# First attention of a two-layer kernel: the first query unit's scores placed behind three blocks of the next unit's maxima instead of ten, four query projections moved between its steps, their low parts computed on GpSimd

## The chip, the cores and the metric

The kernel runs on one core of one Trainium2 chip. The metric is the time of one execution in device microseconds (us). Engines are named as the profile names them: PE is TensorE (PEld its weight loads), DVE is VectorE, ACT is ScalarE, POOL is GpSimd, SP is SyncE.

## The reference, cut to what matters

Two transformer layers follow each other; the change lies in the attention of the first. It has 1024 tokens of width 256, 32 query heads and 8 key heads of width 8, no mask:

```python
q = (X @ Wq).reshape(B, S, N_HEADS, HEAD_DIM).transpose(0, 2, 1, 3)
k = (X @ Wk).reshape(B, S, N_KV_HEADS, HEAD_DIM).transpose(0, 2, 1, 3)
v = (X @ Wv).reshape(B, S, N_KV_HEADS, HEAD_DIM).transpose(0, 2, 1, 3)
k = jnp.repeat(k, num_groups, axis=1)
v = jnp.repeat(v, num_groups, axis=1)
scores = jnp.einsum('bhqd,bhkd->bhqk', q, k) / np.sqrt(HEAD_DIM)
weights = jax.nn.softmax(scores, axis=-1)
out = jnp.einsum('bhqk,bhkd->bhqd', weights, v)
```

Around it stand an adaptive layer norm, a mixture of 16 experts, four further attentions with biases and a second mixture of 64 experts. None of that is touched.

## The kernel before, in words

Matrix products run on PE in a rounded 32-bit format, so an operand that needs full precision is kept as a high part (the rounded value) and a low part (what rounding left), and a product is three products (`three_parts`, L401).

**Projections, called jobs.** `JOBS` (L542) lists ten of them: five 64-column tiles of weights (tile 4 holds the keys, tiles 0 to 3 the queries of two key heads each) times two halves of the tokens. A job is six matmuls into one PSUM bank. The weights stand twice in it, so rows 0 to 63 and rows 64 to 127 of the bank hold the same numbers. ACT rounds the bank into `hi` (`keep_hi`, L807), and DVE makes `qT` of it (`join`, L879): rows 0 to 63 the rounded value, rows 64 to 127 the low part.

**Units.** The attention is cut into 16 units: a key head (4 query heads) and half of the queries. A unit needs the largest score of each query first, and then takes the scores a second time.

- *Maxima.* 32 blocks per unit, each one matmul of 512 columns (`max_blocks`, L691). Blocks go to DVE in tiles of two and of one by turns (banks 4 and 5, and bank 6), and DVE reduces each tile (`find_max`, L888). So there are two buffers: PE may issue a tile only when DVE has finished the tile before the last. Behind a unit's last tile `split_max` (L899) turns the maxima into an operand for PE.
- *Scores.* `spread_q_max` (L680) builds the queries with the maxima in them (`qb`), and eight steps follow, one for each 128 keys. A step has two score pairs (`scores`, L707; PSUM banks 0 and 1 or 2 and 3 by turns), whose exponentials ACT takes (L869), and, two steps late, the product of exponentials and values (`values`, L719). Between the pairs PE issues the maxima of the following units, four blocks per step on average.

Each engine's order is written out by hand with the same tables for all of them. PE and DVE take everything in that order. The *lead* (L746) is what comes ahead of unit 0's scores: in it PE issues the first 42 blocks of maxima (32 of unit 0 and `LEAD = 10` of unit 1), with the values' projection, the keys and six jobs between them, at the places that `AT_KEYS` and `AT_JOB` give (after tile number 8, 10, 14, 16, 20 and 22). The first four jobs run ahead of it. The two score buffers are taken by turns by everything that is not a maximum: jobs, keys, spread queries and score pairs (`s_take`, L549); whoever takes one waits until ACT has emptied it, and after a job also until DVE has joined it.

GpSimd spreads the keys of each key head (L953) and splits the output weights behind the second head's keys.

Of the kernel before, what the change touches and what calls it, by code (L numbers as in the profile page):

```python
# [7 lines left out]
F32 = mybir.dt.float32  # L8
# [487 lines left out]
def attention0_heads(nc, chip, att, norm, T_BANKS, M_BANKS):  # L496
# [4 lines left out]
    UNITS, STEPS = KV_HEADS * NH, NJ  # L501
    LEAD = 10
    KREPS = att.KREPS
# [8 lines left out]
    with ExitStack() as ctx:  # L512
# [11 lines left out]
        rinv = chip.sb("ac_ri", [P, 2, 4, GQ], ctx=ctx)  # L524
        (score_full, score_free, max_full, max_free, m_ready, pv_mm, o_out, zeroed, job_done, order_sem) = (
            chip.sem("ac_" + s) for s in ("sful", "sfre", "mful", "mfre", "mrdy", "pv", "out", "zero", "job", "ord"))
# [14 lines left out]

        JOBS = [(t, half) for t in (4, 0, 1, 2, 3) for half in range(NH)]  # L542
        AT_Q, AT_V, AT_V_TURNED = 0, 2, 6
        AT_KEYS, AT_JOB = {4: 1, 12: 2, 18: 3}, {8: 4, 10: 5, 14: 6, 16: 7, 20: 8, 22: 9}
        s_place = {}
# [3 lines left out]
        def s_take(key):  # L549
            n = len(s_place)  # L550
            s_place[key] = n, n % 2, s_last[n % 2], s_job[n % 2]
            s_last[n % 2] = n + 1
            s_job[n % 2] = key[1] + 1 if key[0] == "job" else 0

        for k in range(2 * NH):
            s_take(("job", k))
        s_take(("rep", 0))
        s_take(("qa", 0))
        for i in range(max(AT_JOB) + 1):
            if i == AT_Q:  # L560
                s_take(("qa", 1))
            if i == AT_V:
                s_take(("v", 0))
            if i == AT_V_TURNED:
                s_take(("v turned", 0))
            if i in AT_KEYS:
                s_take(("rep", AT_KEYS[i]))
            if i in AT_JOB:
                s_take(("job", AT_JOB[i]))
        s_take(("qb", 0))  # L570
        for u in range(UNITS):
            for kt in range(STEPS):
                if kt == REP_STEP and u % NH == 0 and KREPS <= u // NH + 3 < KV_HEADS:
# [41 lines left out]
        def exps_done(u, kt):  # L615

            return s_place[u, kt, 1][0] + 1

        @block.tensor
        def _(pe):  # L620
# [15 lines left out]

            def job(k):
                t, half = JOBS[k]
                cols = slice(half * HALF, (half + 1) * HALF)
                three_parts(ps[:, s_bank(("job", k)), :], nc,  # L640
                            lambda k: wd[0][:, k, t, :, :], lambda k: wd[1][:, k, t, :, :],
                            lambda k: chip.h_hi[:, k, cols], lambda k: chip.h_lo[:, k, cols],
                            range(NC)).then_inc(score_full, 1)

            def values_weights():
                bank = s_bank(("v", 0))
                for half in range(NH):
                    cols = slice(half * HALF, (half + 1) * HALF)
                    last = three_parts(ps[0:KV_HEADS * DH, bank + half, :], nc,
                                       lambda k: wvp[0][:, k, :], lambda k: wvp[1][:, k, :],  # L650
                                       lambda k: chip.h_hi[:, k, cols], lambda k: chip.h_lo[:, k, cols], range(NC))
                last.then_inc(score_full, 1)

# [19 lines left out]
            def spread_q(u):  # L673
                g, qh = group_of(u)
                pe.wait_ge(job_done, NH + (g // 2) * NH + qh + 1)
# [119 lines left out]
        def _(act):  # L795
# [80 lines left out]
        def _(dve):  # L876
# [49 lines left out]
            dve.wait_ge(zeroed, 1)  # L926
            for k in range(2 * NH):
# [1490 lines left out]
```

## Time and profile before

| | |
|---|---|
| median of 3 runs | 1134.89 us (1134.11 to 1135.84) |
| profiled execution, its own time | 1133.51 us |
| span of the profile | 1131.7 us |
| PE busy | 1057.2 us, 93% |
| DVE busy | 798.1 us, 71% |
| ACT busy | 602.4 us, 53% |
| GpSimd busy | 214.4 us, 19% |

The profiled execution is 1.4 us under the median, and its span 1.8 us under its own time. A busy PE in this profile is not PE at its peak, since the ends of matmuls are modelled. Times inside the profile count from the start of the span. The first attention takes from about 30 to about 430 us of it; the lead ends, and unit 0's scores begin, near 79 us, and unit 1's near 104 us.

### The profile page before, as it was taken

Reading aid. Unit: us, or ns where it says so; the run is one execution under the profiler, and the core shown is the slowest. Engines: PE = TensorE matmul, PEld = TensorE weight load, DVE = VectorE, ACT = ScalarE, POOL = GpSimd, SP = SyncE. Lnnn points to the kernel's source line nnn. Section 1 sums busy time; section 2 is a strip of 40 time slices with the busy share of each in tenths; the row PEclk is TensorE's granted clock in tenths of the full one; section 3 lists DMA queues with packets and bytes.
Section 4 is the critical chain, followed back from the end, with each engine's and each line's share of the span. In section 5 each row is a group of like instructions: output and inputs, shape, how many; then the busy total and the mean of one; then the engine's idle time right before and its main releaser. Section 6 shows DMA issues by size and latency. Waiting matters only on the chain. (4 is left out here: it accounts for less than half of the span.)

```text
span 1131.7 us, 15447 instructions
## 1 busy us (share of the span) xinstructions
PE 1057.2 (93%) x5504; PEld 706.3 (62%) x5504; DVE 798.1 (71%) x1230; ACT 602.4 (53%) x831; POOL 214.4 (19%) x166
## 2 busy tenths in 40 slices
PE   7889899999999999899999899999999998999997
PEld 6443333333333333577887688888888776888886
DVE  6588888888888883546666776474745766777766
ACT  2337777777677777342222364353534346666664
POOL 4300101001010100234455000000000513444430
PEclk8889999999999999999999899999999999999999
DMA  4000000000000000313323000000000104544442
GB/s 142 0 1 1 1 1 1 1 1 1 1 1 1 1 1 1 113 51 142 108 97 103 26 17 20 1 19 0 0 0 0 51 25 104 148 141 143 143 121 65
DMA packets 27656, 50.73 MB, mean 45 GB/s; under 512 B 7216, under 2 KB 14128, under 8 KB 27600
## 3 DMA queue, kind: packets, MB, share of 16 engines
q1 hardware_dynamic: 27600, 49.99, 14.6%
q8 instruction: 34, 0.56, 0.2%
q14 instruction: 22, 0.18, 0.1%
HBM read 48.61 MB, written 1.38 MB: 44 GB/s over the span
## 5 line engine op out<-in xcount | busy, mean ns | idle before, releaser
L894 DVE TENSOR_REDUCE ac_mxp<-ps 128x2 f32<-128x1024 f32 (+1 forms) x337 | 311.0, 963 | 55.9 <-PE ps L703 55.7
L869 ACT ACTIVATE ac_p<-ps 128x1024 f32<-128x1024 f32 x256 | 248.2, 1024 | 72.3 <-PE ps L714 68.8
L703 PE MATMUL ps<-a_kk,ac_qa 64*128 64x512 f32 x512 | 163.3, 475 | 36.3 <-DVE ac_mxp L894 31.3
L703 PEld LDWEIGHTS ps<-a_kk,ac_qa 64*128 64x128 f32 x512 | 68.1, 187 | 150.8 <-DVE ac_mxp L894 120.7
L714 PE MATMUL ps<-ac_qb,a_kk 64*128 64x512 f32 x512 | 136.2, 436 | 3.0 <-ACT ac_p L869 1.4
L728 PE MATMUL ps<-ac_p,a_vall 128*32 128x512 f32 x1024 | 137.0, 608 | 0.1
L1460 DVE TENSOR_TENSOR e_hl<-e_hf,e_hh 128x512 fp32r<-128x512 f32 x96 | 103.7, 1118 | 43.1 <-ACT e_hh L1618 42.5
L1720 DVE TENSOR_TENSOR e_hf<-e_t,e_cwb 128x512 f32<-128x512 f32 x96 | 86.3, 926 | 9.3 <-POOL e_hl L1460 9.0
L955 POOL CAST a_kk<-a_krep 32x1024 fp32r<-32x1024 f32 x32 | 33.1, 1034 | 310.3 <-ACT ac_p L869 290.7
L714 PEld LDWEIGHTS ps<-ac_qb,a_kk 64*128 64x128 f32 x512 | 62.6, 187 | 25.1 <-ACT ac_p L869 11.0
L1602 ACT ACTIVATE a_out<-ps 128x512 f32<-128x512 f32 x68 | 40.7, 598 | 60.4 <-PE ps L407 59.1
L1602 ACT ACTIVATE e_a<-ps 128x512 f32<-128x512 f32 x34 | 20.3, 597 | 94.6 <-PE ps L407 94.6
L1618 ACT ACTIVATE e_hh<-e_hf 128x512 fp32r<-128x512 f32 x96 | 55.6, 621 | 25.5 <-DVE e_hf L1720 23.6
L1348 POOL MEMSET e_zero<- 128x1 f32 x2 | 0.2, 98 | 335.3 <-PE ps L407 239.6
L2105 ACT ACTIVATE b_pth<-ps 128x1024 fp32r<-128x1024 f32 x32 | 32.9, 1028 | 50.2 <-PE ps L1997 50.2
L1502 PE MATMUL ps<-e_hh,b_qkh 128*128 128x512 f32 x136 | 54.0, 397 | 2.6 <-ACT e_hh L1618 2.6
L1707 DVE TENSOR_TENSOR e_t<-e_a,ps 128x512 f32<-128x512 f32 x34 | 23.4, 688 | 46.7 <-PE ps L407 32.6
L407 PE MATMUL ps<-h_hi,e_wh 128*128 128x512 f32 x136 | 54.1, 398 | 1.7 <-PEq L1034 1.6
L407 PE MATMUL ps<-h_hi,b_qkh 128*128 128x512 f32 x136 | 54.4, 400 | 0.3 <-PEq L1878 0.3
L407 PE MATMUL ps<-h_lo,b_qkh 128*128 128x512 f32 x136 | 54.3, 399 | 0.0
L407 PE MATMUL ps<-h_hi,b_qkl 128*128 128x512 f32 x136 | 54.1, 398 | 0.0
L1336 POOL TENSOR_TENSOR b_qkl<-e_raw,b_qkh 128x512 fp32r<-128x512 f32 x34 | 53.5, 1575 | 2.7
(259 smaller groups left out, 2148.6 us busy)
## 6 DMA issues: line engine op xcount, KB each, us to landing
e_cwb<-e_cwd SPq DMA_DIRECT2D x64, 256.0 KB, 3.8
e_raw<-in_experts SPq DMA_DIRECT2D x34, 256.0 KB, 2.6
e_cwb<-e_cwd SPq DMA_DIRECT2D x16, 512.0 KB
e_raw<-in_experts SPq DMA_DIRECT2D x17, 384.0 KB, 3.0
mo_w<-in_wmod SPq DMA_DIRECT2D x2, 1536.0 KB, 7.7
x_tok<-in_x SPq DMA_DIRECT2D x2, 512.0 KB, 4.7
out_x<-a_out SPq DMA_DIRECT2D x4, 256.0 KB, 2.3
a_out<-in_rep_k SPq DMA_DIRECT2D x1, 512.0 KB, 8.8
```

The source lines that it names most:

```text
L407: last = nc.tensor.matmul(pe_out, w(k), m(k), start=(opens and i == 0), stop=(closes and i == n - 1))
L703: last = nc.tensor.matmul(ps[:, bank + i, :], qa[rows, u % 2, j * P:(j + 1) * P], kk[g % 2][rows, h, half * HALF:(half + 1) * HALF], start ...
L714: last = nc.tensor.matmul(ps[:, bank + tile, :], kk[group_of(u)[0] % 2][rows, head_of(pair, tile), kt * P:(kt + 1) * P], qb[rows, u % 2, : ...
L728: last = nc.tensor.matmul(ps[h * QUAD:(h + 1) * QUAD, PVB, :], vall[:, group_of(u)[0], kt, :], probs[:, step % SLOTS, h, :], start=(kt == ...
L869: nc.scalar.activation(probs[:, step % SLOTS, pair::2, :], ps[:, bank:bank + 2, :], ACT.Exp, scale=SCALE).then_inc(score_free, 1)
L894: nc.vector.tensor_reduce(flat[:, p:p + size], ps[:, bank:bank + size, :], AX.X, ALU.max)\
L1336: nc.gpsimd.tensor_tensor(w_lo[:], raw[:], w_hi[:].bitcast(F32), ALU.subtract).then_inc(self.w_split, 1)
L1460: op(hl[:, ring, :], source, hh[:, ring, :].bitcast(F32), ALU.subtract).then_inc(hl_done, 1)
L1502: return nc.tensor.matmul(chip.ps[:, c * NH + half, :], w[slot][:, WUP + c * P:WUP + (c + 1) * P], h[:, ring, :], start=opens, stop=closes ...
L1602: nc.scalar.activation(a[:, parity, :], chip.ps[:, bank, :], ACT.Silu if gated else ACT.Relu)\
L1618: nc.scalar.activation(hh[:, ring, :], source, ACT.Copy).then_inc(hh_done, 1)
L1720: nc.vector.tensor_tensor(hf[:, ring, :], t[:, t_slot, half, :], cwb[:, cw_slot, half, :], ALU.mult)\
```

## The change

`LEAD` becomes 3 for unit 0: its scores start behind 35 blocks of maxima, and the lead grows back to 10 over the unit's eight steps (39 blocks of maxima in it instead of 32). Only jobs 4 and 5 stay in the lead, one tile later each. Jobs 6 to 9 stand at the head of steps 1, 3, 5 and 7 of unit 0. The spread keys of heads 2 and 3 come after tiles 20 and 21. For jobs 4 to 9 DVE's `join` is gone: ACT reads the bank three times (rows 64 to 127 rounded into `hi`, the same rows unrounded into a piece of the weights' staging tile, rows 0 to 63 straight into `qT`), and GpSimd subtracts the first from the second. A job's bank is free after the third reading.

```diff
-    LEAD = 10
+    LEAD_FIRST, LEAD = 3, 10
...
+        def raw(k):
+
+            return weights.raw[D // 4:P].rearrange("p k n -> p (k n)")[:, 0:HALF]
...
-        AT_KEYS, AT_JOB = {4: 1, 12: 2, 18: 3}, {8: 4, 10: 5, 14: 6, 16: 7, 20: 8, 22: 9}
+        AT_KEYS = {4: 1, 20: 2, 21: 3}
+        AT_JOB, UNIT_JOB = {9: 4, 14: 5}, {1: 6, 3: 7, 5: 8, 7: 9}
...
-        lead_blocks = m_until(BLOCKS + LEAD)
+        lead_blocks = m_until(BLOCKS + LEAD_FIRST)
...
-                step_blocks[u, kt] = m_until(BLOCKS + LEAD + GQ * (u * STEPS + kt + 1))
+                lead = LEAD if u else LEAD_FIRST + (LEAD - LEAD_FIRST) * (kt + 1) // STEPS
+                step_blocks[u, kt] = m_until(BLOCKS + lead + GQ * (u * STEPS + kt + 1))
...
+        def job_of(eng, k):
+
+            if k < FIRST_JOBS:
+                eng.wait_ge(job_done, k + 1)
+            else:
+                eng.wait_ge(job_low, k - FIRST_JOBS + 1)
...
+                    if u == 0 and kt in UNIT_JOB:
+                        job(UNIT_JOB[kt])
...
-                    act.wait_ge(job_done, k - 1)
-                nc.scalar.activation(hi[:, k % 2, :], ps[:, SCORE_BANKS[slot], :], ACT.Copy).then_inc(score_free, 1)
+                    job_of(act, k - 2)
+                bank = SCORE_BANKS[slot]
+                if k < FIRST_JOBS:
+                    nc.scalar.activation(hi[:, k % 2, :], ps[:, bank, :], ACT.Copy).then_inc(score_free, 1)
+                    return
+                if k == FIRST_JOBS:
+                    act.wait_ge(weights.w_split, 1)
+                else:
+                    job_of(act, k - 1)
+                t, half = JOBS[k]
+                cols = slice(half * HALF, (half + 1) * HALF)
+                nc.scalar.activation(hi[D // 4:P, k % 2, :], ps[D // 4:P, bank, :], ACT.Copy)
+                nc.scalar.activation(raw(k), ps[D // 4:P, bank, :], ACT.Copy)
+                nc.scalar.activation(qT[0:D // 4, t, cols], ps[0:D // 4, bank, :], ACT.Copy).then_inc(score_free, 1)
...
-            for i, x in enumerate(lead_blocks):
+            for x in lead_blocks:
                 find_max(x)
-                if i in AT_JOB:
-                    join(AT_JOB[i])
...
+            def low(k):
+
+                t, half = JOBS[k]
+                pool.wait_ge(score_free, s_place["job", k][0] + 1)
+                nc.gpsimd.tensor_tensor(qT[D // 4:P, t, half * HALF:(half + 1) * HALF], raw(k),
+                                        hi[D // 4:P, k % 2, :].bitcast(F32), ALU.subtract).then_inc(job_low, 1)
+
             pool.wait_ge(att.zeroed, 3)
             for g in range(KV_HEADS):
+                if g == 2:
+                    pool.wait_ge(att.kk_done, 2 * GQ)
+                    for k in range(FIRST_JOBS, len(JOBS)):
+                        low(k)
+                    job_of(pool, len(JOBS) - 1)
```

Three places show how the instructions stand.

PE in the lead, before: `a_kk,ac_qa` are maxima (one matmul is one block), the `ap_wd` rows are a job's six matmuls.

```order
L703 MATMUL ps<-a_kk,ac_qa 128x512 x3
L407 MATMUL ps<-h_hi,ap_wd 128x512
L407 MATMUL ps<-h_lo,ap_wd 128x512
L407 MATMUL ps<-h_hi,ap_wd 128x512 x2
L407 MATMUL ps<-h_lo,ap_wd 128x512
L407 MATMUL ps<-h_hi,ap_wd 128x512
L703 MATMUL ps<-a_kk,ac_qa 128x512 x3
```

PE at unit 0's steps 4 and 5 in the change, with job 8: `ac_p,a_vall` is the product of exponentials and values, `ac_qb,a_kk` are score pairs, and the last two rows are unit 1's `spread_q_max`.

```order
L749 MATMUL ps<-ac_p,a_vall 32x512 x4
L407 MATMUL ps<-h_hi,ap_wd 128x512
L407 MATMUL ps<-h_lo,ap_wd 128x512
L407 MATMUL ps<-h_hi,ap_wd 128x512 x2
L407 MATMUL ps<-h_lo,ap_wd 128x512
L407 MATMUL ps<-h_hi,ap_wd 128x512
L724 MATMUL ps<-a_kk,ac_qa 128x512
L735 MATMUL ps<-ac_qb,a_kk 128x512 x2
L724 MATMUL ps<-a_kk,ac_qa 128x512 x2
L735 MATMUL ps<-ac_qb,a_kk 128x512 x2
L724 MATMUL ps<-a_kk,ac_qa 128x512 x2
L749 MATMUL ps<-ac_p,a_vall 32x512 x4
```

In the lead a job stood between two tiles of maxima alone; now jobs 6 to 9 stand between one step's maxima and the next step's, and jobs 7 to 9 directly behind the four matmuls of `values`.

PE where unit 1's `spread_q_max` (the rows `a_qT,a_repq_r` and `ac_m`) follows step 5 of unit 0, before:

```order
L703 MATMUL ps<-a_kk,ac_qa 128x512
L714 MATMUL ps<-ac_qb,a_kk 128x512 x2
L703 MATMUL ps<-a_kk,ac_qa 128x512
L714 MATMUL ps<-ac_qb,a_kk 128x512 x2
L703 MATMUL ps<-a_kk,ac_qa 128x512 x3
L728 MATMUL ps<-ac_p,a_vall 32x512 x4
L684 MATMUL ps<-a_qT,a_repq_r 128x512
L687 MATMUL ps<-a_id_r,ac_m 128x128 x4
```

Unit 1's last block was the second of these five maxima matmuls, and three more (of unit 2) came behind it; in the change it is the last of the step's five, and `spread_q_max` follows it with only `values` between.

ACT in unit 0 of the change, steps 0 to 3 (`ap_hi`, `ap_w` and `a_qT` are a job's three readings, `ac_p` the exponentials of one score pair); before, eight rows of `ac_p` and one of `ac_qa` stood here:

```order
L907 ACTIVATE ac_p<-ps 128x2x512 x2
L847 ACTIVATE ap_hi<-ps 64x512
L848 ACTIVATE ap_w<-ps 64x512
L849 ACTIVATE a_qT<-ps 64x512
L907 ACTIVATE ac_p<-ps 128x2x512 x4
L847 ACTIVATE ap_hi<-ps 64x512
L848 ACTIVATE ap_w<-ps 64x512
L849 ACTIVATE a_qT<-ps 64x512
L823 ACTIVATE ac_qa<-ps 128x512
```

A job's three readings stand ahead of its own step's exponentials.

## Rows read from the trace of the kernel before

**Rows 1.** The page: busy us, share of the span, instructions.

```profile
PE 1057.2 (93%) x5504; PEld 706.3 (62%) x5504; DVE 798.1 (71%) x1230; ACT 602.4 (53%) x831; POOL 214.4 (19%) x166
```

**Rows 2.** Waits from 80 to 420 us: who waited for whom, us, times, longest.

```profile
PEld ps L703 <- DVE ac_mxp L894: 103.8, 142, 1.1
...
DVE ac_mxp L894 <- PE ps L703: 46.2, 101, 2.0
```

**Rows 3.** Windows: lead, unit 0, unit 1; length, then busy us by engine, PEclk.

```profile
48.90:79.60 30.70, 24.91 (x92) 13.28 (x91) 26.77 (x34) 8.72 (x12) 6.03 (x6) 0.93 0.00 1
79.60:104.25 24.65, 23.49 (x120) 10.31 (x122) 20.07 (x25) 16.82 (x18) 0.00 (x0) 0.80 0.00 1
104.25:127.94 23.69, 21.66 (x140) 8.93 (x138) 20.37 (x26) 17.09 (x19) 0.31 (x1) 1.00 0.00 1
```

**Rows 4.** Timeline, unit 1: start, us, engine, line, operation, [idle before <-releaser].

```profile
105.53 0.50 PE L703 MATMUL ps<-a_kk,ac_qa 64*128 64x512 f32 x2 [0.63 <-DVE ac_mxp L894]
...
105.96 1.06 PE L728 MATMUL ps<-ac_p,a_vall 128*32 128x512 f32 x8
...
106.96 0.50 PE L703 MATMUL ps<-a_kk,ac_qa 64*128 64x512 f32 x1
...
107.50 1.82 DVE L894 TENSOR_REDUCE ac_mxp<-ps 128x1 f32<-128x512 f32 x2 [0.20 <-PE ps L703]
```

**Rows 5.** Timeline, lead: job 6, the tile behind it, ACT, DVE's join.

```profile
60.73 0.50 PE L407 MATMUL ps<-h_hi,ap_wd 128*128 128x512 f32 x1
...
62.31 0.73 PE L703 MATMUL ps<-a_kk,ac_qa 64*128 64x512 f32 x3
...
62.42 0.60 ACT L813 ACTIVATE ap_hi<-ps 128x512 fp32r<-128x512 f32 x1 [2.20 <-PE ps L407]
...
63.05 0.75 DVE L883 SCALAR_TENSOR_TENSOR a_qT<-ap_hi,ap_lane,ps 128x512 fp32r<-128x512 f32 x1 [0.98 <-ACT ap_hi L813]
63.72 0.68 DVE L894 TENSOR_REDUCE ac_mxp<-ps 128x1 f32<-128x512 f32 x1
```

**Rows 6.** Lines by form: joins in the lead, then ACT readings and a GpSimd subtraction.

```profile
L883 DVE SCALAR_TENSOR_TENSOR a_qT<-ap_hi,ap_lane,ps 128x512 fp32r<-128x512 f32 x6 | 4.5, 745 | 3.6 <-ACT ap_hi L813 3.6
...
L828 ACT ACTIVATE ac_p<-ps 64x1024 f32<-64x1024 f32 x1 | 1.0, 1018 | 6.4 <-PE ps L407 6.4
...
L869 ACT ACTIVATE ac_p<-ps 128x1024 f32<-128x1024 f32 x30 | 29.2, 1024 | 8.6 <-PE ps L714 8.2
...
L983 POOL TENSOR_TENSOR ao_wl<-ao_hf,ao_wh 128x512 fp32r<-128x512 f32 x1 | 1.3, 1282 | 0.1
```

**Rows 7.** Timeline: unit 1's last maxima, `split_max`, and `spread_q_max` behind it.

```profile
96.54 0.19 DVE L903 TENSOR_REDUCE ac_nm<-ac_mxp 128x16 f32<-128x32 f32 x1
...
97.08 1.81 DVE L894 TENSOR_REDUCE ac_mxp<-ps 128x1 f32<-128x512 f32 x2
97.99 0.50 PE L684 MATMUL ps<-a_qT,a_repq_r 128*128 128x512 f32 x1
...
98.82 0.49 PE L703 MATMUL ps<-a_kk,ac_qa 64*128 64x512 f32 x1
```

**Rows 8.** Windows of 4 us, as in rows 3: PEclk is the sixth column.

```profile
74.00:78.00 4.00, 2.12 (x7) 0.74 (x6) 3.74 (x6) 0.44 (x1) 0.00 (x0) 1.00 0.00 0
78.00:82.00 4.00, 3.85 (x17) 2.37 (x17) 3.50 (x5) 2.06 (x3) 0.00 (x0) 0.62 0.00 0
...
86.00:90.00 4.00, 4.00 (x17) 1.07 (x15) 1.97 (x3) 1.87 (x3) 0.00 (x0) 0.60 0.00 0
```

**Rows 9.** Timeline: job 8 and a tile of two, both at the lower clock.

```profile
68.40 0.53 PE L407 MATMUL ps<-h_hi,ap_wd 128*128 128x512 f32 x1
...
70.99 1.22 PE L703 MATMUL ps<-a_kk,ac_qa 64*128 64x512 f32 x3
...
83.07 0.80 PE L703 MATMUL ps<-a_kk,ac_qa 64*128 64x512 f32 x2 [0.17 <-DVE ac_mxp L894]
...
83.91 1.82 DVE L894 TENSOR_REDUCE ac_mxp<-ps 128x2 f32<-128x1024 f32 x2 [0.30 <-PE ps L703]
```

More of the change, by code:

```diff
@@ L524, in attention0_heads @@
         rinv = chip.sb("ac_ri", [P, 2, 4, GQ], ctx=ctx)
-        (score_full, score_free, max_full, max_free, m_ready, pv_mm, o_out, zeroed, job_done, order_sem) = (
-            chip.sem("ac_" + s) for s in ("sful", "sfre", "mful", "mfre", "mrdy", "pv", "out", "zero", "job", "ord"))
+        (score_full, score_free, max_full, max_free, m_ready, pv_mm, o_out, zeroed, job_done, job_low, order_sem) = (
+            chip.sem("ac_" + s) for s in ("sful", "sfre", "mful", "mfre", "mrdy", "pv", "out", "zero", "job", "jlow", "ord"))
         vT = probs[0:KV_HEADS * DH, SLOTS - 1, 0:2, :]
+        def raw(k):
+            return weights.raw[D // 4:P].rearrange("p k n -> p (k n)")[:, 0:HALF]
         m4q = m4[:].rearrange("p u q (h r) -> p u q h r", h=GQ)
@@ L552, in s_take @@
             s_last[n % 2] = n + 1
-            s_job[n % 2] = key[1] + 1 if key[0] == "job" else 0
-        for k in range(2 * NH):
+            s_job[n % 2] = key[1] + 1 if key[0] == "job" and key[1] < FIRST_JOBS else 0
+        for k in range(FIRST_JOBS):
             s_take(("job", k))
@@ L558, in attention0_heads @@
         s_take(("qa", 0))
-        for i in range(max(AT_JOB) + 1):
+        for i in range(max(AT_KEYS) + 1):
             if i == AT_Q:
@@ L572, in attention0_heads @@
             for kt in range(STEPS):
+                if u == 0 and kt in UNIT_JOB:
+                    s_take(("job", UNIT_JOB[kt]))
                 if kt == REP_STEP and u % NH == 0 and KREPS <= u // NH + 3 < KV_HEADS:
@@ L635, in m_bank, with job, values_weights @@
                 return MAX_BANKS[n % 2]
-            def job(k):
+            def job(k, first=0, last=NC):
                 t, half = JOBS[k]
                 cols = slice(half * HALF, (half + 1) * HALF)
[L640 to L652, printed above, removed]
+                bank = s_bank(("job", k)) if first == 0 else SCORE_BANKS[s_place["job", k][1]]
+                mm = three_parts(ps[:, bank, :], nc,
+                                 lambda k: wd[0][:, k, t, :, :], lambda k: wd[1][:, k, t, :, :],
+                                 lambda k: chip.h_hi[:, k, cols], lambda k: chip.h_lo[:, k, cols],
+                                 range(first, last), opens=(first == 0), closes=(last == NC))
+                if last == NC:
+                    mm.then_inc(score_full, 1)
+            def values_weights(half):
+                bank = SCORE_BANKS[s_place["v", 0][1]] if half else s_bank(("v", 0))
+                cols = slice(half * HALF, (half + 1) * HALF)
+                last = three_parts(ps[0:KV_HEADS * DH, bank + half, :], nc,
+                                   lambda k: wvp[0][:, k, :], lambda k: wvp[1][:, k, :],
+                                   lambda k: chip.h_hi[:, k, cols], lambda k: chip.h_lo[:, k, cols], range(NC))
+                if half:
+                    last.then_inc(score_full, 1)
             def values_turned():
@@ L674, in spread_q @@
                 g, qh = group_of(u)
-                pe.wait_ge(job_done, NH + (g // 2) * NH + qh + 1)
+                job_of(pe, NH + (g // 2) * NH + qh)
                 nc.tensor.matmul(ps[:, s_bank(("qa", u)), :], repq_r[:, g % 2, :],
@@ L741, in _ @@
             pe.wait_ge(weights.w_split, 1)
-            for k in range(2 * NH):
+            for k in range(FIRST_JOBS):
                 job(k)
@@ L750, in _ @@
                 if i == AT_V:
-                    values_weights()
+                    for half in range(NH):
+                        values_weights(half)
                 if i == AT_V_TURNED:
@@ L761, in _ @@
                 for kt in range(STEPS):
+                    if u == 0 and kt in UNIT_JOB:
+                        job(UNIT_JOB[kt])
                     if kt == turn_step(u) and u:
@@ L811, in keep_hi @@
                 if k >= 2:
-                    act.wait_ge(job_done, k - 1)
-                nc.scalar.activation(hi[:, k % 2, :], ps[:, SCORE_BANKS[slot], :], ACT.Copy).then_inc(score_free, 1)
+                    job_of(act, k - 2)
[8 more added lines that the diff above has]
+                t, half = JOBS[k]
+                cols = slice(half * HALF, (half + 1) * HALF)
+                nc.scalar.activation(hi[D // 4:P, k % 2, :], ps[D // 4:P, bank, :], ACT.Copy)
+                nc.scalar.activation(raw(k), ps[D // 4:P, bank, :], ACT.Copy)
+                nc.scalar.activation(qT[0:D // 4, t, cols], ps[0:D // 4, bank, :], ACT.Copy).then_inc(score_free, 1)
             def keep_keys(g):
@@ L837, in _ @@
             chip.warm_up(ACT.Exp)
-            for k in range(2 * NH):
+            for k in range(FIRST_JOBS):
                 keep_hi(k)
@@ L841, in _ @@
             keep_q(qa, "qa", 0)
-            for i in range(max(AT_JOB) + 1):
+            for i in range(max(AT_KEYS) + 1):
                 if i == AT_Q:
@@ L856, in _ @@
                     step = u * STEPS + kt
+                    if u == 0 and kt in UNIT_JOB:
+                        keep_hi(UNIT_JOB[kt])
                     if kt == REP_STEP and ("rep", u // NH + 3) in s_place and u % NH == 0 and u // NH + 3 >= KREPS:
@@ L926, in _ @@
             dve.wait_ge(zeroed, 1)
-            for k in range(2 * NH):
+            for k in range(FIRST_JOBS):
                 join(k)
-            for i, x in enumerate(lead_blocks):
+            for x in lead_blocks:
                 find_max(x)
-                if i in AT_JOB:
-                    join(AT_JOB[i])
             for u in range(UNITS):
```

1 line of the change is left out of this document (added).

## The prediction

> **What bounds the kernel now.** I read the busy shares first, then the waits of the first attention, then its stretches, then single instructions. PE is busy for 93% of the span and DVE for 71% [rows 1], but the change touches only some 55 us of it, so the shares decide little. In the attention the waits [rows 2] show two engines that hold each other: PE's weight loads for maxima stand 103.8 us for DVE, and DVE stands 46.2 us for maxima from PE. The reader is to see that neither alone is the bound: two buffers of maxima lie between them, and who comes late there sets the pace.
>
> The windows [rows 3] cut out what changes. Common to both kernels is 48.90 us, where DVE goes on behind the values' projection; the first reduction of unit 1's steps is at 104.25. In these 55.35 us DVE works 26.77 + 20.07 = 46.84 and stands 3.93 in the lead and 4.58 in unit 0, 8.51 together. From unit 1 on the order of every engine is the same again, with the same lead, so a shift at that point should arrive at the end whole. I therefore keep DVE's account over this stretch: work removed, standing removed, standing added.
>
> **The rule of the standing.** Unit 1 [rows 4] gives it. At 105.53 DVE has freed a buffer and PE issues a tile; DVE still holds two tiles, one block and two blocks, worth 1.82 us. PE needs 0.43 to get to the values (105.96), 1.00 for them (106.96 is the next tile), and DVE starts on that tile 0.54 later (107.50): 0.43 + 1.00 + 0.54 = 1.97 against 1.82, and DVE stood 0.20. PE's turn is just as long as DVE's stock, so whatever is put into PE's turn is paid in full.
>
> **Removed.** Six joins leave DVE, 745 ns each [rows 6]. In the queue a join takes 0.67 (63.05, next reduction 63.72 [rows 5]): 6 x 0.67 = 4.0 off the work, which leaves 42.8. DVE stood 3.6 before these joins [rows 6], of 3.93 in the lead; that goes too.
>
> **The lead, after.** A job takes PE from its start to the next tile 62.31 - 60.73 = 1.58 [rows 5]. In the lead there are no values, so DVE's stock nearly covers it: laying out tile by tile with the release, 0.43, 1.58 and 0.54 gives 0.79 of standing at job 4 and 0.77 at job 5, 1.6 together. After that DVE runs through, and `spread_q_max` of unit 0 starts near 67.7 instead of 78.03. Some 10 us are gone from the lead, but 7 blocks of maxima (4.3 us of DVE) and four jobs of it only move.
>
> **Unit 0, after.** Where a job stands behind the values, PE's turn is 0.43 + 1.00 + 1.58 + 0.54 = 3.55 against 1.82: DVE stands 1.75. So it is at steps 5 and 7 (1.76, 1.77). Step 1 has no values yet but waits a little for the exponential that frees the bank: 1.06. Step 3 has also the spread of unit 2's queries (0.42) behind the job: 2.19. Sum 6.8.
>
> Then the bank. ACT's three readings: 64 partitions cost what 128 do (1018 and 1024 ns for 1024 columns [rows 6]), so each is a full 0.60 [rows 5], and 1.6 in a row, since following activations overlap by about 0.1. The bank is free 1.69 + 1.6 + 0.06 = 3.35 after the job's start. The score pair that takes it next stands in PE's order, and the maxima behind it with it. At steps 1, 5 and 7 two tiles are already ahead of that pair and DVE loses 0.31, 0.20, 0.17; at step 3 the spread queries shift the turns, the first pair gets the job's bank, only one tile is ahead, and DVE loses 1.1. Sum 1.8.
>
> Then unit 1's maxima. Before, three blocks were queued behind its last one, so DVE went on at 97.08 while PE did `spread_q_max` (97.99 to 98.82) [rows 7]. In the change the last block is the step's last tile. PE finishes the values and waits for `split_max` (96.54 to 97.17); then spread 0.83 and tile 0.54 with DVE empty: 0.06 + 0.83 + 0.54 = 1.4. The small gaps of the other steps and of unit 1's first tile make 1.5.
>
> Standing after: 1.6 + 6.8 + 1.8 + 1.4 + 1.5 = 13.1, plus work 42.8: 55.9 against 55.35. With PE at its full clock the change would cost **+0.5**. The four jobs move from a place where they cost 0.67 + 0.6 each to one where they cost about 2, and that uses up what the joins give.
>
> **The clock.** From 74 to 78 us PE was busy 2.12 of 4 us, with tiles alone, and in the next 4 us the granted clock was 0.62, that is, half speed from 79 on (2.4 to 1.2 GHz); at 86 to 90 it was 0.60 and came back at 89, behind the first dense values [rows 8]. The lead of the change has PE at such tiles alone from about 55.5 to 59 and from 61 to 67, around job 5. So I expect half speed at the start of unit 0, and perhaps at job 5. At half speed a job takes 70.99 - 68.40 = 2.59 instead of 1.58 and a tile 0.84 instead of 0.54 (83.07 to 83.91) [rows 9]. Job 6 (+1.0), a tile (+0.3) and the spread (+0.5) come to +1.8; job 5, half likely, +0.6 of 1.1. The dense job 6 should bring the clock back. Before pays for its own half speed already in the 4.58.
>
> The Trainium skill, TensorE: Matmul & The Clock Gate, section "Part 1: The HAM clock gate", says the throttled state is the default, that activity releases it and that an idle stretch brings it back. By that rule a lead with less for PE to do starts unit 0 slow, as the rows do; without it the sum would stay at +0.5.
>
> Sum: +0.5 + 1.8 + 0.6 = **+2.9**, taken as 3.
>
> **Edits that cost nothing.** ACT gets 12 more readings, 7.2 us at most; in unit 0 four jobs add 4 x 1.6 = 6.4 to 16.8 busy of 24.65 [rows 3], and the unit gets longer. ACT has room; what the readings delay is counted with the bank. GpSimd's subtractions are not in the trace for 64 rows; the nearest is 1282 ns for 128 [rows 6], the lower bound zero. I take 1.3. Nobody waits for them but ACT at the next job, two steps (5 us or more) later, since there is one staging tile; and unit 4's queries, two units later. The cover is gone only above some 3 us each.
>
> The Trainium skill, GPSIMD Engine Reference, section "3. Performance versus the Vector engine", speaks against the change: elementwise work belongs on DVE, GpSimd takes about twice as long. The trace agrees in kind, 1282 against 745 ns. On the path, that would be 6 x 0.5 = +3.2; off it, nothing, which is what I take.
>
> **Rivals.**
> - *The jobs hide in unit 0 as they did in the lead* (faster). PE does stand for DVE in unit 1, 0.63 before the tile at 105.53 [rows 4]. If each job costs DVE 0.64 there, as on average in the lead, standing is 1.6 + 2.6 + 4.6 + 1.4 = 10.2, and with 42.8 it makes 53.0: -2.3, 1132.6 us. Against it: that wait lies ahead of the tile, the job behind it. It decides if DVE stands under 1.2 at a job step. Chance 0.18.
> - *The clock holds* through the jobs: +0.5, 1135.4 us. For it: the fall before came only after some 4 us of tiles alone. Chance 0.22.
> - *Half speed stays* until step 3's job: job 7 +1.0, the values before it +0.9 and all of job 5: 1140.3 us (+5.4). For it: the clock took 10 us to come back in unit 0 before. Chance 0.15.
> - *GpSimd's subtraction holds the next job* (the change would do its work at another engine's price): needs over 3 us each; counted within the last.
> - My forecast: +3. Chance 0.45.
>
> **How the numbers follow.** The profiled execution took 1133.5, 1.4 under the median; the difference is put on the median of the runs, 1134.9 + 3 = **1137.9 us**. A change under 0.2% (2.3 us) can hardly be told from none. My layout may be wrong by 1.5 us. Of the forecast four fifths lie above +2.3, of the case with full clock one fifth below zero: slower 0.36 + 0.15 = 0.51, same 0.09 + 0.17 + 0.07 = 0.33, faster 0.11 + 0.05 = 0.16. The range takes in the slow case and most of the way to the fast one: 1133.0 to 1141.5.
>
> **What would show it.** Unit 0's first `spread_q_max` near 67.7 to 69 us; the unit then 36 to 39 us long instead of 25.7; DVE standing 1.5 to 2.2 before the maxima behind jobs 7, 8 and 9; score pairs waiting for `a_qT` of ACT at steps 1, 3, 5, 7; PE waiting for the last of the three `split_max` instructions at step 6; granted clock of half near 66 to 74. Units 1 to 15 of the same length as before (23.7). The prediction is wrong if DVE's standing between 48.9 us and unit 1 comes out under 11, or if the later units change.

## The result, and the profile after

The changed kernel takes 1142.48 us (median of 4 runs, 1141.44 to 1147.17), the kernel before 1134.50 (4 runs beside them): ratio 1.0080, 95% interval 1.0058 to 1.0103. The forecast was 1137.9 with a range up to 1141.5: the direction was right, the median lies above the range, and +8.0 stands against +3. The profiled execution took 1141.44 us, with a span of 1139.6.

The page and the waits of the whole attention say little more than before [rows 1, 2]: DVE stands 6.1 us longer for maxima, in three waits less.

```profile
PE 1058.6 (93%) x5504; PEld 706.7 (62%) x5504; DVE 793.6 (70%) x1224; ACT 608.1 (53%) x843; POOL 222.2 (19%) x172
```

Waits of the changed kernel from 80 to 420 us: who waited for whom, us, times, longest.

```profile
PEld ps L724 <- DVE ac_mxp L932: 100.8, 138, 1.1
...
DVE ac_mxp L932 <- PE ps L724: 52.3, 98, 3.6
```

The windows that answer to [rows 3] (length, busy us by engine, the sixth column the granted clock) are the lead from the point where DVE goes on behind the values, unit 0 up to the first reduction of unit 1's steps, and unit 1:

```profile
47.18:72.30 25.12, 20.42 (x60) 10.21 (x60) 18.85 (x23) 8.46 (x12) 8.53 (x8) 0.68 0.00 0
72.30:110.95 38.65, 31.50 (x152) 15.42 (x154) 24.60 (x31) 22.89 (x30) 5.11 (x4) 0.90 0.00 1
110.95:134.60 23.65, 21.63 (x140) 8.89 (x138) 20.37 (x26) 17.09 (x19) 0.28 (x1) 1.00 0.00 1
```

The lead is 5.58 us shorter, unit 0 14.00 us longer, unit 1 the same to 0.04. DVE's account (the length of its lead and unit 0 together) is 25.12 + 38.65 = 63.77 us against 55.35: +8.4, which is the whole loss (the spans differ by 7.9). As the prediction said, a shift at this point arrives at the end whole: from unit 3 on the `split_max` of each unit comes 23.7 or 24.9 us behind the last (the final one 23.3), as before.

What stands out is the clock, 0.68 and 0.90. Windows from one change of the clock to the next:

```profile
47.00:56.00 9.00, 6.38 (x32) 3.27 (x29) 8.04 (x10) 4.15 (x6) 6.34 (x7) 1.00 0.00 0
56.00:66.00 10.00, 7.95 (x18) 3.82 (x18) 7.06 (x8) 1.67 (x3) 2.19 (x2) 0.51 0.00 0
66.00:76.50 10.50, 10.44 (x27) 6.15 (x26) 6.26 (x10) 4.76 (x5) 0.00 (x0) 0.50 0.01 2
76.50:83.50 7.00, 4.75 (x25) 1.97 (x27) 5.79 (x7) 5.42 (x7) 1.27 (x1) 0.99 0.00 0
83.50:87.00 3.50, 3.50 (x14) 1.93 (x7) 0.90 (x1) 0.00 (x0) 0.00 (x0) 0.52 0.00 0
87.00:111.00 24.00, 19.12 (x110) 8.51 (x109) 15.44 (x21) 15.53 (x21) 3.83 (x3) 1.00 0.00 1
```

PE ran at half speed (1.2 instead of 2.4 GHz) for 20 us on end, through job 5, the keys, `spread_q_max` and job 6, and once more at job 7. In the second ten of these it was busy 10.44 of 10.50 us while DVE worked 6.26: there PE was the bound. DVE's reductions behind job 5, the second keys, job 6, job 7, step 3's wait for the bank, job 8, unit 1's `spread_q_max` and job 9 (timeline of DVE; the idle time before each in brackets):

```profile
61.53 2.42 DVE L932 TENSOR_REDUCE ac_mxp<-ps 128x1 f32<-128x512 f32 x3 [2.35 <-PE ps L724]
...
70.11 1.23 DVE L932 TENSOR_REDUCE ac_mxp<-ps 128x2 f32<-128x1024 f32 x1 [1.19 <-PE ps L724]
...
77.47 1.82 DVE L932 TENSOR_REDUCE ac_mxp<-ps 128x2 f32<-128x1024 f32 x2 [2.07 <-PE ps L724]
...
88.00 0.69 DVE L932 TENSOR_REDUCE ac_mxp<-ps 128x1 f32<-128x512 f32 x1 [3.60 <-PE ps L724]
89.84 1.23 DVE L932 TENSOR_REDUCE ac_mxp<-ps 128x2 f32<-128x1024 f32 x1 [1.15 <-PE ps L724]
...
96.55 0.69 DVE L932 TENSOR_REDUCE ac_mxp<-ps 128x1 f32<-128x512 f32 x1 [1.77 <-PE ps L724]
...
102.03 0.69 DVE L932 TENSOR_REDUCE ac_mxp<-ps 128x1 f32<-128x512 f32 x1 [1.47 <-PE ps L724]
...
107.45 1.82 DVE L932 TENSOR_REDUCE ac_mxp<-ps 128x1 f32<-128x512 f32 x2 [1.77 <-PE ps L724]
```

Where the clock was full, the waits are the predicted ones: 1.76, 1.77, 1.1 and 1.4 had been worked out, 1.77, 1.77, 1.15 and 1.47 are read. At half clock they are not. One profile shows one execution; over the whole program the granted clock was 0.974 to 0.976 in all four of the change, so the others had about as much of half speed.

### The profile page after: what moved, and what is told of

Read it like the earlier page. It is cut to its first block and busy times, and to the rows that moved or that the text cites. A ratio compares the mean times of both kernels' runs of the same rounds, so it can differ in the third digit from the quotient of the medians.

```text
span 1139.6 us, 15455 instructions
## 1 busy us (share of the span) xinstructions
PE 1058.6 (93%) x5504; PEld 706.7 (62%) x5504; DVE 793.6 (70%) x1224; ACT 608.1 (53%) x843; POOL 222.2 (19%) x172
## 5 line engine op out<-in xcount | busy, mean ns | idle before, releaser
L1666 ACT ACTIVATE e_hh<-e_hf 128x512 fp32r<-128x512 f32 x96 | 55.6, 621 | 25.5 <-DVE e_hf L1768 23.6
```

Of the source, the lines that this page charges most:

```text
L1666: nc.scalar.activation(hh[:, ring, :], source, ACT.Copy).then_inc(hh_done, 1)
```

## The experiments

Theory A: the places of the jobs cost what the sum says, and the rest is PE at 1.2 GHz in the thinned lead and at jobs 5 to 7. Rivals: B, the places make the whole loss and the clock is a side effect; C, ACT's readings and GpSimd's subtractions; D, the short lead itself. "Extra matmuls" write a bank that nobody has filled yet, and their product is overwritten; they only keep PE at work:

```diff
+            def filler(n):
+                for _ in range(n):
+                    nc.tensor.matmul(ps[:, PVB, :], rk_r[:, 0, :], qT[:, 4, 0:HALF], start=True, stop=True)
```

Each ratio is to the kernel before in the same round, whose median was 1133.73 to 1134.68 us:

| run | median, us (runs) | ratio to the kernel before | interval |
|---|---|---|---|
| low parts alone | 1131.60 (12) | 0.9980 | 0.9964 to 0.9997 |
| short lead alone | 1136.70 (10) | 1.0031 | 1.0013 to 1.0048 |
| places alone | 1141.05 (4) | 1.0081 | 1.0049 to 1.0113 |
| change, fed | 1138.85 (8) | 1.0045 | 1.0029 to 1.0061 |
| change, fed lightly | 1141.12 (5) | 1.0060 | 1.0035 to 1.0085 |
| change, fed in its waits | 1137.78 (11) | 1.0030 | 1.0016 to 1.0043 |
| before, fed | 1130.49 (11) | 0.9965 | 0.9953 to 0.9978 |
| fed lightly, one-matmul jobs | 1135.72 (10) | 1.0027 | 1.0010 to 1.0043 |
| fed lightly, one reading | 1136.87 (10) | 1.0015 | 1.0000 to 1.0030 |
| even jobs, unfed | 1130.93 (10) | 0.9970 | 0.9955 to 0.9986 |
| even jobs, fed | 1128.27 (12) | 0.9953 | 0.9938 to 0.9968 |
| even halved jobs, fed | 1128.96 (12) | 0.9957 | 0.9943 to 0.9972 |

### Which part of the change

**Low parts alone** (lead of ten, jobs and keys at their places of before):

```diff
-    LEAD_FIRST, LEAD = 3, 10
+    LEAD_FIRST, LEAD = 10, 10
...
-        AT_JOB, UNIT_JOB = {9: 4, 14: 5}, {1: 6, 3: 7, 5: 8, 7: 9}
+        AT_JOB, UNIT_JOB = {8: 4, 10: 5, 14: 6, 16: 7, 20: 8, 22: 9}, {}
```

> Of the change only the three ACT readings and GpSimd's subtraction for jobs 4 to 9; lead of ten and all places as before. Theories A and B: the six joins (4.0 us) and the standing before them (3.6) leave DVE and about 0.75 per job comes instead, so DVE's account up to unit 1 falls by some 2.9 us: 1131.5 to 1133, with the clock as before. Theory C (the readings and subtractions themselves cost time): 1134.5 or more.

1131.60, faster, if by little: at the old places the readings and subtractions gain on the whole, so C falls there; what the readings cost behind the values is read further below. By DVE's account the run gains 3.5 us. One loss is in it: job 6 stood for its bank, since ACT stood for GpSimd, whose first low part came only behind the split of the output weights. PE's and then ACT's timeline of that place:

```profile
60.35 0.50 PE L407 MATMUL ps<-h_hi,ap_wd 128*128 128x512 f32 x1 [0.78 <-ACT a_qT L849]
```

```profile
58.62 0.59 ACT L847 ACTIVATE ap_hi<-ps 64x512 fp32r<-64x512 f32 x1 [2.41 <-POOL a_qT L987]
```

**Short lead alone** (against the change; keys too at their places of before):

```diff
-        AT_JOB, UNIT_JOB = {9: 4, 14: 5}, {1: 6, 3: 7, 5: 8, 7: 9}
+        AT_JOB, UNIT_JOB = {8: 4, 10: 5, 14: 6, 16: 7, 20: 8, 22: 9}, {}
```

> As e2_lows_only, with unit 0's scores behind 3 blocks of unit 1's maxima instead of 10. Theories A and B: the blocks only move, the wait for unit 1's split_max adds 1.4: 1133 to 1135. Theory D (the small lead itself is the loss, since unit 0's steps then hold 39 blocks): 1138 or more.

1136.70 fell between the two expectations: a lead of three costs by itself, 5.1 us over the low parts alone, where the whole change is 10.9 over them. The clock was half from 75.5 to 86 and from 96 to 106.5, and the wait behind `split_max` fell into the second stretch (2.42 us).

**Places alone** (against the change):

```diff
-    LEAD_FIRST, LEAD = 3, 10
+    LEAD_FIRST, LEAD = 10, 10
```

> The change with the lead of ten left as it was: jobs 6 to 9 in unit 0's steps, lows on GpSimd. Theory A: the lead of maxima without jobs is 4 us longer still and runs at half speed, jobs 6 and 7 too: about the time of the change less the 1.4 of the split_max wait, 1139 to 1142. Theory B: the same. Theory D: 1136 or less.

1141.05, as slow as the whole change: the loss does not need the short lead, so D falls as its cause, and the places of the four jobs carry it. (Over the low parts alone the short lead costs 5.1, the places 9.5, both together 10.9: they do not add.) The clock was half from 57 to 60 and from 64 to 81 here too. So the places could act in two ways, by a longer turn in unit 0 and by a lead that no longer keeps the clock up; the next runs part them.

### The clock

**Change, fed**: in the lead from tile 9 on where there is no job, and ahead of the last tiles of steps 0 to 2.

```diff
+                elif i >= 9:
+                    filler(3 if i % 2 else 1)
...
+                    if u == 0 and kt < 3:
+                        filler(2)
                     for x in blocks[2:]:
```

> The changed kernel with extra matmuls on PE that nobody reads (columns 0 to 511 of the keys' projection into the bank of the values' product, before that product begins): behind the lead's tiles 9 to 22 that have no job, three behind a tile of one block and one behind a tile of two, and two before the last tiles of unit 0's steps 0 to 2. Theory A (half the loss is PE at 1.2 GHz in the thinned lead and at jobs 5, 6 and 7): the granted clock stays at 1.00 from 50 us to the end of unit 0, and the time falls by about 5 us to some 1137. Theory B (the loss is the place of the jobs behind the values, and the waits for their banks; the clock is a side effect): it falls by less than 2 us, to 1140 or more. If the clock stays low in spite of the extra matmuls, the run decides nothing.

1138.85, with the clock at full speed from 46 us on: 3.6 us under the change, between the two expectations. The extra matmuls cost something themselves (reductions in the lead stood 0.35 to 0.63 behind them), so two lighter ways were tried.

**Change, fed lightly**:

```diff
+                elif i >= 9:
+                    filler(2 if i % 2 else 1)
...
+                    if u == 0 and kt < 3:
+                        filler(1)
```

> The change with fewer extra matmuls for PE than in the first fed run (two behind a one-block tile instead of three, one behind a two-block tile, in the lead from tile 9 on; one instead of two in steps 0 to 2 of unit 0). In the first fed run the extra matmuls themselves held the next tile: reductions waited 0.35 and 0.63 by turns in the lead and 1.10 at step 0. Theory A (half the loss is PE at the lower clock): the clock stays at full speed, the delays of the extra matmuls go (about 2 us), so 1136 to 1137 us, 1.5 to 3 above the kernel before, which is the ledger without its clock term (+0.5 to +2). Rival (the extra matmuls bought nothing but their place, or are too few to hold the clock): half clock in unit 0 again and 1139.5 to 1142.5.

1141.12, a miss: the clock held in the lead but fell from 79 to 86, and job 7 cost 3.61 as in the change, where the first fed run has 1.94. Of the rival's two forms this is the second, too few to hold the clock; that feeding buys nothing it does not show. It shows the price of half clock at one step, 1.7 us.

**Change, fed in its waits**: the light feeding in the lead, and in steps 0 to 2 where PE stands anyway:

```diff
+                    if u == 0 and kt < 3:
+                        filler(kt)
                     for x in blocks[0:1]:
...
+                    if u == 0 and kt < 2:
+                        filler(1 + kt)
                     scores(u, kt, 1, 1 - tile)
+                    if u == 0 and kt < 3:
+                        filler(1)
```

> The change once more with extra matmuls, as in the light fed run in the lead, and in steps 0 to 2 of unit 0 put where PE stands for ACT or DVE anyway (ahead of the second score pair of steps 0 and 1, ahead of the first tile of steps 1 and 2, and one ahead of each step's last tile). The two fed runs differ in the clock alone as to jobs 6 and 7: full speed throughout gave 1138.85 with extra matmuls that cost 4.2 in gaps of their own, half speed from 79 to 86 gave 1141.1 with few. Theory A: at full clock the terms of the sum stand as predicted, so work 43.5 plus standing 12.9 and 1 to 2 for the extra matmuls, 57.5 to 58.5 against 55.3 of before: 1136.5 to 1138 us. Rival (the places alone make the whole loss, whatever the clock): 1141 or more even at full clock. If the clock falls again, 1139 to 1142, and the run says nothing of it.

1137.78, as theory A has it, and 4.7 us under the change; over the whole program the granted clock was 0.983 to 0.986 in its 11 runs. Its account, windows and its waits (jobs 5, 6 and 7, bank, job 8, `split_max`, job 9):

```profile
46.91:106.34 59.43, 52.52 (x239) 25.49 (x240) 43.55 (x53) 31.47 (x42) 13.69 (x12) 1.00 0.00 1
56.00:66.00 10.00, 10.00 (x34) 4.89 (x34) 8.40 (x10) 2.35 (x4) 1.96 (x2) 1.00 0.00 0
66.00:76.00 10.00, 9.65 (x41) 5.31 (x41) 6.71 (x10) 6.82 (x10) 0.88 (x1) 1.00 0.01 2
76.00:86.00 10.00, 8.65 (x43) 3.91 (x46) 6.35 (x7) 5.97 (x9) 1.68 (x2) 1.00 0.00 0
```

```profile
59.65 0.69 DVE L945 TENSOR_REDUCE ac_mxp<-ps 128x1 f32<-128x512 f32 x1 [0.79 <-PE ps L724]
...
74.02 1.82 DVE L945 TENSOR_REDUCE ac_mxp<-ps 128x2 f32<-128x1024 f32 x2 [1.53 <-PE ps L724]
...
83.36 0.69 DVE L945 TENSOR_REDUCE ac_mxp<-ps 128x1 f32<-128x512 f32 x1 [2.00 <-PE ps L724]
85.21 1.23 DVE L945 TENSOR_REDUCE ac_mxp<-ps 128x2 f32<-128x1024 f32 x1 [1.16 <-PE ps L724]
...
91.94 0.69 DVE L945 TENSOR_REDUCE ac_mxp<-ps 128x1 f32<-128x512 f32 x1 [1.78 <-PE ps L724]
...
97.42 0.69 DVE L945 TENSOR_REDUCE ac_mxp<-ps 128x1 f32<-128x512 f32 x1 [1.47 <-PE ps L724]
...
102.84 0.69 DVE L945 TENSOR_REDUCE ac_mxp<-ps 128x1 f32<-128x512 f32 x1 [1.77 <-PE ps L724]
```

At full clock job 5 costs 0.79 (2.35 in the change), job 7 2.00 (3.60); everything that the change did at full clock already is the same to 0.01.

**Before, fed**, at the end of the lead and in steps 0 and 1:

```diff
+                elif i >= 23:
+                    filler(2 if i % 2 else 1)
...
+                    if u == 0 and kt < 2:
+                        filler(1)
```

> The kernel before with one or two extra matmuls behind the last tiles of its lead and in steps 0 and 1 of unit 0, nothing else. Before runs at half clock from 79 to 89 and stands 4.58 in unit 0; at full clock units 1 and on stand about 3.3. If the clock costs what theory A says, 1.5 to 3 us less than before: 1131.5 to 1133; a rival that holds PE's clock to be off the path where DVE sets the pace gives 1134 to 1136.

1130.49, more than expected: 4.2 us under the kernel before, though only 1.6 us less in DVE's account (46.02 to 99.81). The profiled execution was itself at half clock from 51 to 54, where the join of job 4 stood 1.85 instead of 1.00; unit 0 alone, 77.22 to 99.81, takes 22.59 us against 24.65, and the wait of 2.01 in it becomes 0.63. The rest of the median lies outside this stretch or in other executions, and no trace here places it: over the whole program the granted clock was 0.975 to 0.985 in the runs of the kernel before, 0.983 to 0.989 in the fed ones. From 79 to 89 us, first before, then before fed (there already 2 to 4 us further on in its work):

```profile
79.00:89.00 10.00, 9.64 (x33) 4.26 (x33) 7.75 (x9) 6.49 (x7) 0.00 (x0) 0.50 0.00 0
```

```profile
79.00:89.00 10.00, 8.64 (x51) 3.56 (x49) 8.87 (x11) 7.46 (x10) 0.00 (x0) 1.00 0.00 0
```

At full clock DVE gets 8.87 us of work done in these ten instead of 7.75. So half clock is no peculiarity of the change: both kernels pay for it, and with both fed the change is still 1137.78 - 1130.49 = 7.3 us behind by the medians, 59.43 - 53.79 = 5.6 by DVE's accounts. Some 2 of these are delays by the extra matmuls: 0.40 and 0.41 in the lead, 0.49 at step 0, and at step 1 what job 6 and the wait behind it have beyond 1.29 (lightly fed) and 0.24 (change). The rest, 3.6 to 5.3, is put down to the places. That does not contradict the +0.5 of the full-clock sum, which was reckoned against a kernel before at its own half clock: with the 1.6 to 4.2 us that feeding takes off that kernel, +0.5 becomes 2.1 to 4.7.

### The turn and the bank

**One-matmul jobs** (on the lightly fed change):

```diff
+                if k >= 6:
+                    nc.tensor.matmul(ps[:, bank, :], wd[0][:, 0, t, :, :], chip.h_hi[:, 0, cols],
+                                     start=True, stop=True).then_inc(score_full, 1)
+                    return
```

> As the light fed run, but jobs 6 to 9 are one matmul instead of six (five of the six products of each are left out, so those queries are not the reference's). If DVE's standing at the job steps is PE's turn paid in full, a turn becomes some 1.15 us shorter and standing 1.3, 1.9, 1.8, 1.8 becomes about 0.2, 0.8, 0.6, 0.6: 4 to 5 us less than the light fed run, so about 1132 us. Rival (the bank that waits for ACT's three readings, or the order of the blocks, sets the pace): less than 2 us. The clock must be at full speed in both for the comparison.

5.4 us less. The clock fell in this run as well (52.3 to 55.6, where job 4 cost 2.00, and 76.5 to 83), so the size is read at jobs 8 and 9, both at full clock: 0.62 and 0.62, where 0.6 was expected and six matmuls cost 1.77. DVE's timeline:

```profile
91.82 1.82 DVE L945 TENSOR_REDUCE ac_mxp<-ps 128x1 f32<-128x512 f32 x2 [0.62 <-PE ps L728]
...
101.58 0.69 DVE L945 TENSOR_REDUCE ac_mxp<-ps 128x1 f32<-128x512 f32 x1 [0.62 <-PE ps L728]
```

From its start to the next tile the job takes PE 0.43 us (90.86 to 91.29) instead of 1.58, and DVE stands 0.62 instead of 1.77, 1.15 less both times: PE's turn is paid in full, as the rule of the standing has it.

**One reading** (on the lightly fed change):

```diff
-                nc.scalar.activation(hi[D // 4:P, k % 2, :], ps[D // 4:P, bank, :], ACT.Copy)
-                nc.scalar.activation(raw(k), ps[D // 4:P, bank, :], ACT.Copy)
+                if k < 6:
+                    nc.scalar.activation(hi[D // 4:P, k % 2, :], ps[D // 4:P, bank, :], ACT.Copy)
+                    nc.scalar.activation(raw(k), ps[D // 4:P, bank, :], ACT.Copy)
```

> As the light fed run, but ACT reads the banks of jobs 6 to 9 once instead of three times (their rounded and unrounded copies for the low part are left out, so the low parts of those queries are not the reference's). The bank is free 1.0 us earlier. By the ledger only the waits for the bank go: 0.3 + 1.1 + 0.2 + 0.2, so 1.0 to 1.8 us less than the light fed run. If ACT's readings are what makes the job steps long, 4 us or more.

1136.87, 4.25 less than the lightly fed run. The medians don't compare at one clock (half from 79 to 86 there, from 93.5 to 104 here). In the gaps, the wait of 1.16 for the bank at step 3 is gone, with 0.87 at step 1 and 0.24 behind job 8, 2.3 together, while jobs 7 and 8 cost 2.02 and 1.78 with one reading as with three. The readings cost the bank, not the turn.

### Versions that gain

**Even jobs, unfed** (against the low parts alone: jobs evenly in the lead, and GpSimd's split of the output weights behind the low parts):

```diff
-        AT_JOB, UNIT_JOB = {8: 4, 10: 5, 14: 6, 16: 7, 20: 8, 22: 9}, {}
+        AT_JOB, UNIT_JOB = {8: 4, 11: 5, 14: 6, 17: 7, 20: 8, 23: 9}, {}
...
-                if g == 1:
-                    pool.wait_ge(att.kk_done, 2 * GQ)
-                    ao.split(pool, nc.gpsimd)
-                    pool.wait_ge(ao.w_split, 1)
...
                     job_of(pool, len(JOBS) - 1)
+                    ao.split(pool, nc.gpsimd)
+                    pool.wait_ge(ao.w_split, 1)
```

> The version with the low parts on GpSimd, jobs evenly spread in a lead of ten and the weights' split behind them, without the extra matmuls. If the gain of the fed one (ratio 0.9953) is from the clock, this one is near the run with low parts alone, 1131 to 1132 us; if from the even spread and the later split, 1128 to 1129. By the gaps of that run (1.64 behind job 6, of which an even job keeps 0.8; about 2.5 for the half clock around 86): 1130 to 1131.

1130.93, as expected. ACT no longer waits for GpSimd in the lead (5.4 us in three waits with the low parts alone). Yet the even places are not shown to gain by themselves: the intervals of the two runs overlap, and DVE's account is 52.34 us against 51.89.

**Even jobs, fed** (the same with before's feeding, from tile 24 on):

> The low parts on GpSimd with the lead of ten and all six jobs in the lead, as in the run with the low parts alone (ratio 0.998), with three alterations: jobs after tiles 8, 11, 14, 17, 20, 23 instead of by pairs, GpSimd's split of the output weights behind the low parts instead of ahead of them, and one or two extra matmuls for PE behind the last tiles of the lead and in steps 0 and 1 of unit 0. If ACT's wait for the one staging tile (a stand of 1.64 behind job 6) and half clock from 75.5 to 86 (a stand of 2.1 at 86.2 and gaps of 0.3) cost what they seem to, 2 to 3.5 us less than that run: 1128 to 1130 us, ratio 0.995 to 0.997. If the clock costs nothing there: 1131 us.

1128.27, the fastest, 14 us under the change. DVE's whole account, 50.97 us against 52.34 unfed and 55.35 before, at full clock:

```profile
47.04:98.01 50.97, 45.53 (x220) 22.44 (x221) 43.00 (x53) 31.64 (x42) 13.77 (x12) 1.00 0.00 1
```

**Even halved jobs, fed**: three matmuls of a job behind one tile, three behind the next.

```diff
+                if i - 1 in AT_JOB:
+                    job(AT_JOB[i - 1], 1, NC)
...
-                    job(AT_JOB[i])
+                    job(AT_JOB[i], 0, 1)
```

> The fastest version so far (even, fed, ratio 0.9953) with each of the six jobs of the lead cut in two: its first three matmuls behind one tile, the last three behind the next. By the rule of the standing a job of six matmuls makes PE's turn 0.43 + 1.58 + 0.54 against DVE's stock of 1.82 and DVE stands 0.8 to 0.9, five or six times; a half makes it 0.43 + 0.85 + 0.54 = 1.82, so DVE should stand 0 to 0.2. 3.5 to 4.5 us less: 1124 to 1125 us. If PE's work as such and not its turn is what DVE waits for, 1128 as before.

1128.96: a miss, and by DVE's account nothing changed, 50.97 us again. Each half made DVE stand, two rows for one:

```profile
61.46 0.69 DVE L943 TENSOR_REDUCE ac_mxp<-ps 128x1 f32<-128x512 f32 x1 [0.53 <-PE ps L724]
...
62.79 1.22 DVE L943 TENSOR_REDUCE ac_mxp<-ps 128x2 f32<-128x1024 f32 x1 [0.64 <-PE ps L724]
```

The likely reason, not tested: both halves lie in one round of three blocks, and with them PE has more to do in that round than DVE. Halves that lie further apart weren't tried.

## Why the prediction was right or wrong

DVE's account, term by term (standing in us; "fed" is the change fed in its waits; the last two rows add up the waits that the timeline lists, beside which 0.3 us in the change and 0.8 in the fed run are too short to be listed):

| term | predicted | change | fed |
|---|---|---|---|
| work | 42.8 | 43.45 | 43.55 |
| jobs 4 and 5 | 0.79, 0.77 | 0.77, 2.35 | 0.76, 0.79 |
| jobs 6 and 7 | 1.06, 2.19 | 2.07, 3.60 | 1.53, 2.00 |
| jobs 8 and 9 | 1.76, 1.77 | 1.77, 1.77 | 1.78, 1.77 |
| bank, step 3 | 1.1 | 1.15 | 1.16 |
| bank, steps 1, 5, 7 | 0.31, 0.20, 0.17 | 0.24, 0.24, 0.25 | 0.65, 0.24, 0.25 |
| unit 1's `split_max` | 1.4 | 1.47 | 1.47 |
| small gaps and unit 1's first tile | 1.5 | 4.34 | 2.66 |
| standing at full clock | 13.1 | | 15.06 |
| standing with the clock | 15.5 | 20.02 | |

- **Right: the mechanism at full clock.** Every full-clock term is met to 0.2 us but job 6, step 1 and the small gaps, where the extra matmuls add to the fed run; without their 1.95 us its 15.06 is 13.1, as worked out. The rival "the jobs hide in unit 0" is refuted: no job step of six matmuls cost under 1.29 us. So is "the clock holds".
- **Wrong: the size of the clock term.** The step that failed is "I expect half speed at the start of unit 0, and perhaps at job 5", sized +1.8 and +0.6. Standing was 20.0 against the 13.1 of full clock, so the clock cost 6.9, not 2.4; that is 4.5 of the 5.5 us by which the account missed, the rest being work (0.65) and gaps too short to list (0.3). Half speed began at 56, ahead of job 5, and not near 66: job 5 cost 2.35, and unit 0's `spread_q_max` started at 70.00 in a lead that had begun 1.7 us earlier, not near 67.7. It ran through all tiles, keys and spreads up to job 6 (small gaps 4.34 instead of 1.5). Job 6 brought full speed back at 76.6, as the text said, but it did not last to job 7, which the text had taken for granted: the clock fell at 83.5 and job 7 cost 3.60. The rival "half speed stays" named that price (1140.3) and had 0.15; even it left out the lead's tiles. The direction came right by the clock too: the sum without it, +0.5, was within what the layout could be wrong by.
- **Why the rows misled.** The windows of [rows 8] showed a fall behind four us of tiles alone, with 2.12 us of PE in them. The change's first fall came behind a stretch with job 4 in it:

```profile
52.00:56.30 4.30, 3.11 (x12) 1.62 (x12) 3.52 (x5) 1.67 (x3) 4.02 (x5) 0.98 0.00 0
56.50:60.50 4.00, 3.38 (x9) 2.11 (x8) 2.39 (x3) 0.00 (x0) 0.43 (x1) 0.50 0.00 0
```

```profile
55.29 1.21 PE L724 MATMUL ps<-a_kk,ac_qa 64*128 64x512 f32 x3 [1.10 <-DVE ac_mxp L932]
```

  PE was busy 3.11 of 4.30 us there, and its longest wait, for DVE at 55.29, was 1.10. A fall inside the lead was in the rows besides: job 8 of [rows 9] stands at the lower clock and the lead of [rows 3] at 0.93, but the prediction took only the price from them. The trace of the kernel before has half speed from 68.7 to 72.1, beginning in job 8:

```profile
69.00:72.00 3.00, 3.00 (x8) 1.54 (x7) 1.57 (x5) 0.60 (x1) 0.00 (x0) 0.50 0.00 0
```

  There it ended 3.4 us later, behind job 8 and the tile after it; in the change it went on through job 5.
- **Slightly off: the joins.** Work fell by 46.84 - 43.45 = 3.4, not 4.0. The joins took more than that: with the jobs even and fed it fell by 3.8, to 43.00. In the change more reductions start behind a wait, and those do not overlap the one before.
- **Right: what costs nothing.** GpSimd's subtractions delayed nobody in the changed kernel, and with the low parts alone, where the jobs follow each other faster, they did (2.41). Here the cover named in the prediction was two steps, and there it is two tiles.

The Trainium skill, TensorE: Matmul & The Clock Gate, has in the table of "Part 1: The HAM clock gate" the throttled state come back after idleness. This trace does not agree, if that means one long idle stretch: PE had stood no more than 1.10 us at a time between 48 and 56 us and 0.73 between 79.5 and 83.5, and the clock fell all the same. So read, the rule would have left the change at +0.5.

What stays open: the fall is not predicted by any rule that these runs yield. Light and heavier feeding differ by a few matmuls, and one fell at 79 where the other did not. The order of the instructions alone does not settle it either: the lightly fed change and its version with one-matmul jobs issue the same matmuls up to job 6, behind the same waits (0.60 and 0.72 or 0.73 us ahead of job 4), and one trace falls during job 4, the other not; the fall cost 1.2 us there. How the medians of the fed runs divide between clock and extra matmuls is known only to about 1 us.

## What to carry to other kernels

Where two engines hand buffers to each other, compare the turn of one with the stock of the other at the very place where work is put: a turn as long as the stock pays every addition in full, and the same job was cheap (0.8) among maxima alone and dear (1.8 to 2.0) behind the values. Before work is taken out of a stretch in which PE waits, read the granted clock there and behind it, and count each later matmul at either level, since thinning one stretch can slow the next two. And take the cheap part of a change by itself: the low parts on GpSimd gain 0.2%, and 0.5% with even places and PE kept at work, where by DVE's account it is the clock that gains and not the places.

## What the runs showed of the hardware

Matmuls that compute nothing make a kernel faster where they hold the clock: 1134.68 to 1130.49 us from ten in the kernel before. Where the clock falls can differ between executions of the same instructions (job 4 cost 0.76 at full clock and 2.00 in a fall). On half the partitions nothing is saved: GpSimd's subtraction took 1271 ns on 64 rows and 1282 on 128 [rows 6], ACT's reading 592 and 598. By line in the changed kernel:

```profile
L987 POOL TENSOR_TENSOR a_qT<-ap_w,ap_hi 64x512 fp32r<-64x512 f32 x6 | 7.6, 1271 | 46.8 <-ACT a_qT L849 46.8
```

```profile
L847 ACT ACTIVATE ap_hi<-ps 64x512 fp32r<-64x512 f32 x6 | 3.6, 592 | 20.0 <-PE ps L407 20.0
...
L839 ACT ACTIVATE ap_hi<-ps 128x512 fp32r<-128x512 f32 x4 | 2.4, 598 | 3.1 <-PE ps L407 2.3 <-DVE a_qT L921 0.8
```
